# Attention's end in a fused four-layer kernel: the first image's path to the next stage moved among the last two pairs

## Chip, cores and metric

One NeuronCore of a Trainium2 chip runs the whole program. The metric is the device time of one execution in microseconds. Five engines run their own queues in order and meet at semaphores: TensorE (PE; PEld is its weight load), VectorE (DVE), ScalarE (ACT), GpSimd (POOL) and SyncE (SP).

## The reference, cut to what matters

The input has 2 images of 16x16 positions and 64 channels. Four layers follow, each a mixer and an expert layer with a residual and a norm before each. The change touches the second layer: neighbourhood attention (8 heads, 7x7 window) and the norm, router and first products of the expert layer behind it.

```python
x = x + _L1_conv_ref(_ln_c(x), qkv_w, qkv_b, proj_w, proj_b, rpb)
t = _to_tokens(x)
t = t + _L1_ffn_ref(_ln_t(t), Wg, bg, W1, b1, W2, b2)

# _L1_conv_ref, from the scores on
attn = jax.nn.softmax(attn.reshape(b, nh, h, w, k * k), axis=-1)
out = jnp.einsum('bnijac,bniajcd->bnijd', attn, v_nb)
out = out @ proj_w.T + proj_b

# _L1_ffn_ref
gate_logits = xf @ Wg + bg
top_w, top_i = jax.lax.top_k(gate_logits, TOP_K)
top_w = jax.nn.softmax(top_w, axis=-1)
for e in range(E):
    h = jax.nn.gelu(xf @ W1[e] + b1[e], approximate=False)
    out = out + w_dense[:, e:e + 1] * (h @ W2[e] + b2[e])
```

## The kernel before, in words

Each engine has one block of code, and the order in which that block is written is the order of its queue; nothing else schedules the work. Semaphores with counted values join the engines. Work is split by image (`im`, 256 tokens each, two tiles of 128).

Attention runs over eight pairs of heads, `v` = 0 to 7, four for each image. For a pair TensorE makes `scores` (line 1181, two pairs ahead), VectorE adds the bias and takes the maximum (`masked_scores`), ScalarE makes four exponents (L719), VectorE inverts their sums (`inverse_sums`, L1824), GpSimd multiplies the probabilities by them (L524), TensorE transposes them (`probs_turn`, L1207, eight instructions) and ScalarE and VectorE copy one half each out of PSUM (`probs_copy`, L362 and L364). After every second pair TensorE makes the products of two pairs with the values (`values_of_four`, L1223) into bank 7. When an image's four pairs are summed, ScalarE copies bank 7 to `at` (`attended` on ScalarE, L711), TensorE projects it (`attention_out`, L1145), and VectorE adds the residual (`attended` on VectorE, L1831).

Then the expert layer begins: the norm's statistics on VectorE (`norm`, up to L1461), the power on GpSimd (`norm_scale`, L462), the normed rows on VectorE (`normed_rows`, L1469), their transposes on TensorE (`turn`, L790), the copy to `xt` (`turned`, L582 on ScalarE for the first image, L1486 on VectorE for the second), the router's logits (`logits_of`, L1041), the router on VectorE (`router_top`, L1609 to L1632, whose end is called the gap and releases a tanh on ScalarE, L687), and `hidden` (L1052 and L1054, four pairs of matmuls into banks 1 to 4). Each bank of hidden products gets a Gelu on ScalarE (L666), `down` (L1067) multiplies them by the second weights. `hidden(1, im, p)` for `p` > 0 may write a bank only when the Gelu of that bank is done:

```python
if j >= 4:
    pe.wait_ge(hid_ready, base + j - 2)
```

`experts(1, 0)` on TensorE makes `attention_out(1)` between its first two hidden blocks, then the second image's norm follows, whose transposes are `turn(3, 1)` inside `experts(1, 0)`, behind `hidden(1, 0, 2)`. ScalarE holds one table of functions at a time; `preload_act_table` (L731 for this stage) changes it from the exponent's to the Gelu's.

## Time and profile before

| what | value |
|---|---|
| time, median of 3 runs | 285.53 us (282.74 to 286.88) |
| the profiled execution, its own time | 285.91 us |
| its span, first to last instruction | 283.6 us |
| mean granted TensorE clock | 0.987 |
| TensorE busy | 264.6 us, 93% of the span |
| VectorE busy | 221.6 us, 78% |
| ScalarE busy | 157.2 us, 55% |
| GpSimd busy | 128.8 us, 45% |
| chain that ended last | PE 51%, DVE 26%, issue 11%, ACT 6%, POOL 4% |

All instants in this document count from the first instruction of the span. The profiled execution takes 2.3 us more than its span, and it is one execution: its time can be set against the three others. A busy TensorE is not a fast one: the granted clock says at which rate it worked (1.00 is 2.4 GHz, 0.50 is 1.2 GHz). A wait in brackets behind a row is the idle time of that engine just before the row, with the engine and line that ended it.

### The profile page before, as it was taken

Reading aid. Unit: us, or ns where it says so; the run is one execution under the profiler, and the core shown is the slowest. Engines: PE = TensorE matmul, PEld = TensorE weight load, DVE = VectorE, ACT = ScalarE, POOL = GpSimd, SP = SyncE. Lnnn points to the kernel's source line nnn. Section 1 sums busy time; section 2 is a strip of 40 time slices with the busy share of each in tenths; the row PEclk is TensorE's granted clock in tenths of the full one; section 3 lists DMA queues with packets and bytes.
Section 4 is the critical chain, followed back from the end, with each engine's and each line's share of the span. In section 5 each row is a group of like instructions: output and inputs, shape, how many; then the busy total and the mean of one; then the engine's idle time right before and its main releaser. Section 6 shows DMA issues by size and latency. Waiting matters only on the chain.

```text
span 283.6 us, 5079 instructions
## 1 busy us (share of the span) xinstructions
PE 264.6 (93%) x1804; PEld 139.2 (49%) x1817; DVE 221.6 (78%) x591; ACT 157.2 (55%) x355; POOL 128.8 (45%) x93
## 2 busy tenths in 40 slices
PE   8999999899999999899999898799999899999993
PEld 2442323222223456555556577565556655665661
DVE  3426999999999998998776986444768547899774
ACT  2346656555555654555575689456851558544451
POOL 4401899999999997662100445200001000000165
PEclk9999999999999999999999999959999999999999
DMA  5995000000000000003300000000000000000000
GB/s 150 285 395 227 2 0 0 3 0 1 2 1 0 0 2 0 2 0 97 128 2 1 1 2 0 2 2 0 1 3 0 0 2 1 2 0 2 1 0 19
DMA packets 5290, 9.50 MB, mean 34 GB/s; under 512 B 2721, under 2 KB 3425, under 8 KB 5010
## 3 DMA queue, kind: packets, MB, share of 16 engines
q1 hardware_dynamic: 5266, 9.19, 9.6%
q8 instruction: 14, 0.23, 0.4%
q14 instruction: 10, 0.08, 0.1%
HBM read 9.06 MB, written 0.13 MB: 32 GB/s over the span
## 4 chain that ended last, share of the span: by engine, by line
PE 51%; DVE 26%; issue 11%; ACT 6%; POOL 4%; POOLq 0%; DVEq 0%; ACTq 0%
DVE arena L1583 12%; PE ps L1052 7%; PE ps L1067 7%; DVE arena L1546 4%; PE ps L982 3%; PE ps L826 3%; PE ps L1349 3%; PE ps L910 2%; ACT arena L719 2%; PE ps L784 2%; PE ps L790 2%; PE ps L1304 2%; PE ps L1085 2%; PE ps L970 2%; PE ps L904 2%
## 5 line engine op out<-in xcount | busy, mean ns | idle before, releaser
L509 POOL TENSOR_TENSOR arena<-arena 128x1024 f32<-128x1024 f32 x31 | 72.5, 2358 | 11.7 <-DVE arena L1583 11.6
L1583 DVE TENSOR_TENSOR_SCAN arena<-ps,arena 128x1024 f32<-128x1024 f32 x32 | 72.5, 2280 | 0.6 <-ACT ps L629 0.5
L462 POOL TENSOR_TENSOR rstd<-ve,mhalf 128x2 f32<-128x2 f32 x14 | 9.9, 705 | 95.7 <-DVE ve L1461 88.2
L635 ACT ACTIVATE ps<-ps,aneg 128x510 f32<-128x510 f32 x48 | 29.7, 657 | 14.5 <-PE ps L910 14.4
L1546 DVE TENSOR_TENSOR arena<-ps,arena 128x1024 f32<-128x1024 f32 x26 | 31.1, 1201 | 0.7 <-PE ps L924 0.5
L666 ACT ACTIVATE arena<-ps,cols 128x256 f32<-128x256 f32 x64 | 25.7, 473 | 10.1 <-PE ps L1054 7.1
L910 PE MATMUL ps<-arena 32*128 32x510 f32 x96 | 27.5, 635 | 1.9 <-DVE arena L1546 1.2
L982 PE MATMUL ps<-idle 128*128 128x512 bf16 x97 | 26.5, 381 | 1.6 <-issue 1.4
L1052 PE MATMUL ps<-xt,arena 64*128 64x256 f32 x64 | 20.5, 437 | 1.3 <-ACT arena L666 1.2
L924 PE MATMUL ps<-arena 32*128 32x512 f32 x76 | 21.2, 634 | 0.0
L1054 PE MATMUL ps<-xt,arena 64*128 64x256 f32 x64 | 20.6, 439 | 0.0
L982 PEld LDWEIGHTS ps<-idle 128*128 128x128 bf16 x108 | 8.1, 99 | 23.5 <-issue 18.6
L629 ACT ACTIVATE ps<-ps,aneg 128x255 f32<-128x255 f32 x32 | 12.3, 448 | 10.3 <-PE ps L904 10.3
L1067 PE MATMUL ps<-arena 128*64 128x256 f32 x128 | 17.9, 402 | 0.0
L1349 PE MATMUL ps<-xt,arena 64*128 64x256 f32 x64 | 16.5, 392 | 0.7 <-DVE arena L1924 0.7
L666 ACT ACTIVATE arena<-ps,b1f 128x256 f32<-128x256 f32 x32 | 12.7, 473 | 7.6 <-PE ps L1054 7.1
L1690 DVE SCALAR_TENSOR_TENSOR x<-ps,ww,x 128x64 f32<-128x64 f32 x56 | 11.8, 276 | 6.1 <-PE ps L1085 6.1
L1350 PE MATMUL ps<-xt,arena 64*128 64x256 f32 x64 | 16.5, 392 | 0.0
L524 POOL TENSOR_TENSOR arena<-arena,rrec 128x704 f32<-128x704 f32 x8 | 11.1, 1381 | 11.2 <-DVE rrec L1824 11.2
L768 ACT ACTIVATE arena<-ps 128x512 f32<-128x512 f32 x16 | 9.5, 596 | 11.2 <-PE ps L1350 11.2
L910 PEld LDWEIGHTS ps<-arena 32*128 32x128 f32 x96 | 7.7, 183 | 16.4 <-DVE arena L1546 9.3
L719 ACT ACTIVATE arena<-arena,nmx 128x176 f32<-128x176 f32 x32 | 13.7, 433 | 3.2 <-DVE nmx L1819 3.2
(213 smaller groups left out, 575.5 us busy)
## 6 DMA issues: line engine op xcount, KB each, us to landing
arena<-in_w SPq DMA_DIRECT2D x5, 512.0 KB, 5.8
bias<-in_rpb SPq DMA_DIRECT2D x1, 1408.0 KB, 8.4
w<-in_w SPq DMA_DIRECT2D x2, 512.0 KB, 6.2
arena<-in_w SPq DMA_DIRECT2D x1, 1024.0 KB, 11.3
arena<-in_w_conv SPq DMA_DIRECT2D x1, 576.0 KB, 3.9
w_bc<-in_w_bc SPq DMA_DIRECT2D x1, 512.0 KB, 6.2
c<-in_c SPq DMA_DIRECT2D x1, 336.0 KB, 5.4
arena<-in_spread SPq DMA_DIRECT2D x1, 256.0 KB, 6.4
```

The lines of the kernel that those rows point to most:

```text
L509: pool.tensor_tensor(hc_of(i), states_of(i), token_row(i, 1), ALU.mult).then_inc(hc_done, 1)
L635: act.activation(a, a, ACT.Exp, scale=aneg[:, q:q + 1]).then_inc(exp_done, 1)
L666: act.activation(hid[:, j], bank(1 + j % 4)[:, 0:HALF], func, bias=b1).then_inc(hid_ready, 1)
L910: pe.matmul(dst, spread[rows_, m], src, start=True, stop=True).then_inc(dspread, 1)
L924: last = pe.matmul(bank(input_bank(i) + s), spread[rows_, m], dd[rows_, i // PAIRS_PER_DIR, 1], start=True, stop=True)
L982: pe.matmul(bank(6), idle[:, 0:P], idle[:], start=False, stop=False, skip_group_check=True)
L1052: pe.matmul(bank(1 + j % 4)[:, 0:HALF], w1_block(f, blk), img(xt[0:CH], im), start=True, stop=True)\
L1054: pe.matmul(bank(2 + j % 4)[:, 0:HALF], w1_block(f, blk + 2), img(xt[CH:P], im), start=True, stop=True)\
L1067: last = pe.matmul(ps[o:o + CH, 5 + p % 2, 0:HALF], w2[f][:, 4 * p + 2 * (q % 2) + q // 2], hid[:, j], start=(q < 2), stop=(q >= 2), skip_ ...
L1349: pe.matmul(bank(a)[:, o:o + HALF], w1_block(3, j), img(xt[0:CH], im), start=True, stop=True)
L1546: dve.tensor_tensor(states_of(i), inputs if i < WHOLE else segments(inputs), token_row(i, 0), ALU.mult).then_inc(mul_done, 1)
L1583: dve.tensor_tensor_scan(h, decay_banks(i).rearrange("p s l -> p (s l)"), h, 0.0, ALU.mult, ALU.add).then_inc(scan_done, 1)
```

## The change

No instruction is added or removed, apart from waits; several stand in another place of their engine's queue.

- ScalarE: `attended(0)` goes from pair 6 to pair 5, the table load from behind `attended(1)` to the place behind the last exponents, `turned(3)` ahead of the last `probs_copy`, and `attended(1)` behind the fourth Gelu of the next stage.
- TensorE: `attention_out(0)` follows `probs_turn(5)`; `turn(3, 0)` stands between the last two `probs_turn`; logits and `hidden(1, 0, 0)` come ahead of the last `values_of_four`; `attention_out(1)` follows `hidden(1, 0, 1)`.
- VectorE: `attended(0)` and `norm(3, 0)` go ahead of the last `inverse_sums`, `normed_rows(3, 0)` ahead of the last two `probs_copy`.
- GpSimd: `norm_scale(3, 0)` goes ahead of the last pair's normalisation.

```diff
--- before.py
+++ after.py
@@ -519,10 +519,12 @@
             norm_scale(2, 0)
             norm_scale(2, 1)
             for v in range(IMAGES * HEAD_PAIRS):
+                if v == IMAGES * HEAD_PAIRS - 1:
+                    norm_scale(3, 0)
                 pool.wait_ge(inverse, v + 1)
                 w = pr[:, 4 * (v % 4):4 * (v % 4) + 4]
                 pool.tensor_tensor(w, w, spread_last(rrec[:, 4 * v:4 * v + 4], KEYS), ALU.mult).then_inc(normed, 1)
-            for n, im in NORMS[4:-1]:
+            for n, im in NORMS[5:-1]:
                 norm_scale(n, im)
 
             def by_expert(im, q):
@@ -655,6 +657,11 @@
                     o = w1[0][:, 2 * p * P:(2 * p + 2) * P]
                     act.activation(o, o, ACT.Copy, scale=col("ln_g", p)).then_inc(w1_scaled, 1)
 
+            def attended(im):
+
+                act.wait_ge(pv, HEAD_PAIRS * im + HEAD_PAIRS)
+                act.activation(at[:, im], bank(7), ACT.Copy).then_inc(at_sb, 1)
+
             def experts(f, im, func):
                 stage = IMAGES * f + im
                 base = 16 * stage
@@ -663,6 +670,8 @@
                     p, q = divmod(j, 4)
                     blk = 4 * p + 2 * (q % 2) + q // 2
                     b1 = b1f[:, blk:blk + 1] if f == 0 else col(f"b1_{f}", blk)
+                    if stage == 2 and j == 4:
+                        attended(1)
                     act.activation(hid[:, j], bank(1 + j % 4)[:, 0:HALF], func, bias=b1).then_inc(hid_ready, 1)
                     if j == (5 if stage == 0 else 1):
                         second_gate(f, im)
@@ -705,11 +714,6 @@
                     act.activation(img(kf[:, a], im), bank(7 if im else 4)[:, HALF * a:HALF * a + HALF], ACT.Identity,
                                    bias=col("k_b", a)).then_inc(k_sb, 1)
 
-            def attended(im):
-
-                act.wait_ge(pv, HEAD_PAIRS * im + HEAD_PAIRS)
-                act.activation(at[:, im], bank(7), ACT.Copy).then_inc(at_sb, 1)
-
             keys(0)
             for v in range(IMAGES * HEAD_PAIRS):
                 act.wait_ge(negmax, v + 1)
@@ -720,15 +724,14 @@
                                    accum_out=rsum[:, unit:unit + 1]).then_inc(prob, 1)
                 if v == 1:
                     keys(1)
-                if v == 6:
+                if v == HEAD_PAIRS + 1:
                     attended(0)
+                if v == IMAGES * HEAD_PAIRS - 1:
+                    act.preload_act_table(ACT.Gelu)
                 if v >= 1:
                     probs_copy(act, 2 * v - 2)
+            turned(3)
             probs_copy(act, 2 * IMAGES * HEAD_PAIRS - 2)
-            turned(3)
-            attended(1)
-
-            act.preload_act_table(ACT.Gelu)
             experts(1, 0, ACT.Gelu)
             experts(1, 1, ACT.Gelu)
 
@@ -1100,11 +1103,11 @@
                 n = LN_OF_FFN[f]
                 stage = IMAGES * f + im
                 got(f"wr_{f}", f"w2_{f}", f"w1_{f}")
-                if im == 0:
+                if im == 0 and stage != 2:
                     hidden(f, 0, 0)
+                hidden(f, im, 1)
                 if stage == 2:
                     attention_out(1)
-                hidden(f, im, 1)
                 if f == 2:
                     position_count(im)
                 down(f, im, 0)
@@ -1271,19 +1274,22 @@
                     scores(v + 2)
                 if v == 1:
                     projected_values(1)
-                if v == HEAD_PAIRS + 2:
-                    attention_out(0)
                 if v == HEAD_PAIRS + 1:
                     pe.wait_ge(v_sb, 2)
                 if v and v % 2 == 0:
                     if v == HEAD_PAIRS + 2:
                         pe.wait_ge(at_sb, 1)
                     values_of_four(v - 2)
+                if v == IMAGES * HEAD_PAIRS - 1:
+                    turn(3, 0)
                 probs_turn(v)
-            values_of_four(IMAGES * HEAD_PAIRS - 2)
-            turn(3, 0)
+                if v == HEAD_PAIRS + 1:
+                    attention_out(0)
             turned(3, 0)
             logits_of(1, 0)
+            got("wr_1", "w2_1", "w1_1")
+            hidden(1, 0, 0)
+            values_of_four(IMAGES * HEAD_PAIRS - 2)
 
             def involution_hidden(im):
 
@@ -1864,12 +1870,12 @@
                         xb, src = with_bias(im)
                         mark(dve.tensor_tensor(xb, src, pr_b, ALU.add))
                 probs_copy(dve, 2 * (v - 2) + 1)
-            inverse_sums(IMAGES * HEAD_PAIRS - 1)
-            probs_copy(dve, 2 * (IMAGES * HEAD_PAIRS - 2) + 1)
             attended(0)
             norm(3, 0)
+            inverse_sums(IMAGES * HEAD_PAIRS - 1)
+            normed_rows(3, 0)
+            probs_copy(dve, 2 * (IMAGES * HEAD_PAIRS - 2) + 1)
             probs_copy(dve, 2 * (IMAGES * HEAD_PAIRS - 1) + 1)
-            normed_rows(3, 0)
             router_top(1, 0)
             attended(1)
 
```

The queue of TensorE at the end of attention before; `turn` is L790, the last products with the values L1223, the logits L1041, hidden L1052 and L1054, the projection L1145:

```order
L1207 MATMUL ps<-ident,arena 88x128 [waits pt_sb_dve]
L1207 MATMUL ps<-ident,arena 88x128 x3
L1223 MATMUL ps<-arena,vz_all 32x128 [waits pt_sb_dve,pt_sb_act]
L1223 MATMUL ps<-arena,vz_all 32x128 x15
L790 MATMUL ps<-ident,xn 128x128 [waits ln_ready] x2
L1041 MATMUL ps<-wr_1,xt 128x8 [waits xt_sb_act]
L1041 MATMUL ps<-wr_1,xt 128x8
L1052 MATMUL ps<-xt,arena 128x256 [waits l_w1_1,l_w2_1,l_wr_1]
L1054 MATMUL ps<-xt,arena 128x256
L1052 MATMUL ps<-xt,arena 128x256
L1054 MATMUL ps<-xt,arena 128x256
L1145 MATMUL ps<-w_pr,arena 128x64 [waits logits_read,at_sb]
```

The same place now (line numbers are larger by 3):

```order
L793 MATMUL ps<-ident,xn 128x128 [waits ln_ready] x2
L1210 MATMUL ps<-ident,arena 88x128 [waits pt_sb_act,normed]
L1210 MATMUL ps<-ident,arena 88x128 x3
L1210 MATMUL ps<-ident,arena 88x128 [waits pt_sb_dve]
L1210 MATMUL ps<-ident,arena 88x128 x3
L1044 MATMUL ps<-wr_1,xt 128x8 [waits xt_sb_act]
L1044 MATMUL ps<-wr_1,xt 128x8
L1055 MATMUL ps<-xt,arena 128x256 [waits l_w1_1,l_w2_1,l_wr_1]
L1057 MATMUL ps<-xt,arena 128x256
L1055 MATMUL ps<-xt,arena 128x256
L1057 MATMUL ps<-xt,arena 128x256
L1226 MATMUL ps<-arena,vz_all 32x128 [waits pt_sb_dve,pt_sb_act]
```

The transposes of the first image's norm stand ahead of the last pair's, and the products with the values behind the first hidden block.

ScalarE from the exponents of pair 6 on (pairs are counted from 0), before; L711 is `attended`, L582 `turned`, L731 the table load:

```order
L719 ACTIVATE arena,rsum<-arena,nmx 128x176 x3
L711 ACTIVATE arena<-ps 128x512 [waits pv]
L362 ACTIVATE arena<-ps 88x512 [waits pv,pt_ps]
L719 ACTIVATE arena,rsum<-arena,nmx 128x176 [waits pt_ps,negmax]
L719 ACTIVATE arena,rsum<-arena,nmx 128x176 x3
L362 ACTIVATE arena<-ps 88x512 [waits pv,pt_ps] x2
L582 ACTIVATE xt<-ps 128x256 [waits xt_ps_0]
L711 ACTIVATE arena<-ps 128x512 [waits pv]
L731 ACT_TABLE_LOAD
L666 ACTIVATE arena<-ps,cols 128x256 [waits hid_ps] x2
```

The same place now, from the exponents of pair 5 on:

```order
L723 ACTIVATE arena,rsum<-arena,nmx 128x176 x3
L663 ACTIVATE arena<-ps 128x512 [waits pv]
L362 ACTIVATE arena<-ps 88x512 [waits pv,pt_ps]
L723 ACTIVATE arena,rsum<-arena,nmx 128x176 [waits pt_ps,negmax]
L723 ACTIVATE arena,rsum<-arena,nmx 128x176 x3
L362 ACTIVATE arena<-ps 88x512 [waits pv,pt_ps]
L723 ACTIVATE arena,rsum<-arena,nmx 128x176 [waits pt_ps,negmax]
L723 ACTIVATE arena,rsum<-arena,nmx 128x176 x3
L730 ACT_TABLE_LOAD
L362 ACTIVATE arena<-ps 88x512 [waits pv,pt_ps]
L584 ACTIVATE xt<-ps 128x256 [waits xt_ps_0]
L362 ACTIVATE arena<-ps 88x512 [waits pv,pt_ps]
```

`attended(0)` has moved up past four exponents and a copy, and the table load past two copies, `turned` and `attended(1)`, which stands further down now.

VectorE from the last pass of the attention's loop on, before; L1831 is `attended(0)`, L1469 the normed rows:

```order
L364 COPY arena<-ps 88x512 [waits pv,pt_ps]
L1824 RECIPROCAL rrec<-rsum 128x4 [waits prob]
L364 COPY arena<-ps 88x512 [waits pv,pt_ps]
L1831 TENSOR_TENSOR x<-arena,ps 128x128 [waits dve_step,apr_ps]
L1452 BN_STATS stats<-x 128x6 [waits resid]
L1452 BN_STATS stats<-x 128x6
L1455 BN_AGGR mv<-stats 128x2 [waits dve_step]
L1455 BN_AGGR mv<-stats 128x2
L1461 TENSOR_SCALAR ve<-mv 128x2 [waits dve_step]
L364 COPY arena<-ps 88x512 [waits pv,pt_ps]
L1469 TENSOR_SCALAR xn<-x,mv,rstd 128x128 [waits rstd_ready]
L1469 TENSOR_SCALAR xn<-x,mv,rstd 128x128
```

The same place now (line numbers larger by 6):

```order
L1830 RECIPROCAL rrec<-rsum 128x4 [waits prob]
L364 COPY arena<-ps 88x512 [waits pv,pt_ps]
L1837 TENSOR_TENSOR x<-arena,ps 128x128 [waits dve_step,apr_ps]
L1458 BN_STATS stats<-x 128x6 [waits resid]
L1458 BN_STATS stats<-x 128x6
L1461 BN_AGGR mv<-stats 128x2 [waits dve_step]
L1461 BN_AGGR mv<-stats 128x2
L1467 TENSOR_SCALAR ve<-mv 128x2 [waits dve_step]
L1830 RECIPROCAL rrec<-rsum 128x4 [waits prob]
L1475 TENSOR_SCALAR xn<-x,mv,rstd 128x128 [waits rstd_ready]
L1475 TENSOR_SCALAR xn<-x,mv,rstd 128x128
L364 COPY arena<-ps 88x512 [waits pv,pt_ps] x2
```

The addition and the statistics no longer stand behind the last reciprocal and a copy, and both copies stand behind the normed rows. On GpSimd one power (L462, 128x2) now stands between the seventh and the eighth normalisation (L524).

## Rows read from the trace of the kernel before

**Rows 1.** The page: granted TensorE clock in 40 slices, tenths.

```profile
PEclk9999999999999999999999999959999999999999
```

**Rows 2.** Windows: stretch, length, busy PE, PEld, DVE, ACT, POOL (count), clock, DMA.

```profile
178.80:183.40 4.60, 2.54 (x43) 1.87 (x42) 2.94 (x10) 1.24 (x4) 1.38 (x2) 1.00 0.00 0
184.20:190.90 6.70, 6.70 (x30) 4.55 (x30) 3.39 (x19) 4.28 (x10) 0.70 (x1) 0.50 0.01 2
191.10:220.00 28.90, 28.10 (x185) 16.91 (x182) 20.00 (x94) 15.08 (x36) 2.19 (x3) 1.00 0.00 1
222.00:225.50 3.50, 2.42 (x18) 1.62 (x20) 2.09 (x13) 2.13 (x7) 0.32 (x1) 1.00 0.00 0
```

**Rows 3.** Timeline of TensorE: start, length (us), instruction, count, wait before, releaser.

```profile
175.70 1.10 PE L1145 MATMUL ps<-w_pr,arena 128*128 128x64 f32 x8 [0.60 <-ACT arena L711]
...
179.53 1.08 PE L1207 MATMUL ps<-ident,arena 128*88 128x128 f32 x8 [0.71 <-POOL arena L524]
181.48 1.08 PE L1223 MATMUL ps<-arena,vz_all 88*32 88x128 f32 x32 [0.87 <-DVE arena L364]
...
183.40 0.61 PE L1041 MATMUL ps<-wr,xt 128*128 128x8 f32 x4 [0.47 <-ACT xt L582]
183.94 0.66 PE L1052 MATMUL ps<-xt,arena 64*128 64x256 f32 x1
...
185.83 1.97 PE L1145 MATMUL ps<-w_pr,arena 128*128 128x64 f32 x8
...
191.32 0.48 PE L1052 MATMUL ps<-xt,arena 64*128 64x256 f32 x1
...
192.39 0.44 PE L790 MATMUL ps<-ident,xn 128*128 128x128 f32 x2
192.75 1.08 PE L1067 MATMUL ps<-arena 128*64 128x256 f32 x8
```

**Rows 4.** Timeline of ScalarE, same stretch.

```profile
172.88 0.59 ACT L362 ACTIVATE arena<-ps 88x512 f32<-88x512 f32 x1 [0.57 <-PE ps L1207]
...
175.07 0.58 ACT L711 ACTIVATE arena<-ps 128x512 f32<-128x512 f32 x1
...
183.85 1.28 ACT L731 ACT_TABLE_LOAD   x1
185.15 0.84 ACT L666 ACTIVATE arena<-ps,cols 128x256 f32<-128x256 f32 x2
...
185.97 0.84 ACT L666 ACTIVATE arena<-ps,cols 128x256 f32<-128x256 f32 x2
```

**Rows 5.** Timeline of VectorE, same stretch.

```profile
175.44 0.66 DVE L364 COPY arena<-ps 88x512 f32<-88x512 f32 x1
...
179.47 0.27 DVE L1831 TENSOR_TENSOR x<-arena,ps 128x128 f32<-128x128 f32 x1
...
180.65 0.69 DVE L364 COPY arena<-ps 88x512 f32<-88x512 f32 x1
181.42 0.60 DVE L1469 TENSOR_SCALAR xn<-x,mv,rstd 128x128 f32<-128x128 f32 x2
...
185.65 0.17 DVE L1632 TENSOR_REDUCE m<-d 128x2 f32<-128x16 f32 x1
...
189.81 0.60 DVE L1469 TENSOR_SCALAR xn<-x,mv,rstd 128x128 f32<-128x128 f32 x2 [0.81 <-POOL rstd L462]
```

**Rows 6.** Timeline of GpSimd, same stretch.

```profile
178.12 1.36 POOL L524 TENSOR_TENSOR arena<-arena,rrec 128x704 f32<-128x704 f32 x1 [1.16 <-DVE rrec L1824]
180.69 0.70 POOL L462 TENSOR_TENSOR rstd<-ve,mhalf 128x2 f32<-128x2 f32 x1 [1.21 <-DVE ve L1461]
```

**Rows 7.** VectorE by line (least, median, most ns, starts); GpSimd's timeline.

```profile
L1515 DVE TENSOR_SCALAR arena<-ident,cols x2: 1159/1226/1294, 10.3 to 10.5; 128x128 f32<-128x128 f32 x2
...
L1591 DVE TENSOR_TENSOR arena<-arena x2: 679/1144/1610, 128.1 to 129.6; 128x512 f32<-128x512 f32 x2
...
9.76 1.80 POOL L480 MEMSET vz_all<- 88x2048 f32 x1 [3.75 <-DVE arena L1503]
```

## What the change should do, predicted from these rows

> **What bounds the kernel now.** I began with the page's slices. TensorE is busy for 93% of the span (table above), and the row of the granted clock holds one digit that is not 9, a 5 in the slice that begins at 184.3 us [rows 1]. So TensorE's order of work sets the time, and one place in it has two faults at once: shortly before that slice the engine has holes, and in it the clock is at half. The windows give both their size: from 178.8 to 183.4 us TensorE is busy 2.54 of 4.60 us at full clock; from 184.2 to 190.9 us it is busy all the time at a granted clock of 0.50, the lower of its two levels, 1.2 instead of 2.4 GHz; from 191.1 us on it is back at 1.00 [rows 2]. This is the end of the attention stage and the start of the expert layer behind it, which is where the change lies.
>
> Next the order of time on TensorE through that place [rows 3]: it waits 0.60 us before the projection of the first image (175.70), 0.71 us before the last pair's transposes (179.53), 0.87 us before the last products with the values (181.48) and 0.47 us before the logits (183.40). A block of four matmul pairs of `hidden` takes 1.89 us where the clock is down (183.94 to 185.83) and 1.07 us where it is up (191.32 to 192.39). The same stretch on ScalarE, VectorE and GpSimd [rows 4 to 6] says who holds these waits. I measure the change at one landmark, the transposes of the second image's norm, `turn(3, 1)`, which start at 192.39 us [rows 3]. Behind them both kernels have the same rows and TensorE is the bound again (28.10 busy of 28.90 us [rows 2]), so what is won by then should reach the end one for one.
>
> **Part 1, the projection of the first image.** ScalarE's copy `attended(0)` goes one pair earlier, into a gap of 0.57 us that ends at 172.88 us [rows 4]; its products are finished by then, so it costs at most the few hundredths by which its 0.58 us exceed the gap. `attention_out(0)` then follows `probs_turn(5)`, which ended at 175.70 - 0.60 = 175.10 us [rows 3], and ends at 176.20. VectorE is free at 175.44 + 0.66 = 176.10 us [rows 5]. From its addition (179.47) to GpSimd's power (180.69) were 1.22 us, from there to the normed rows (181.42) 0.73 us, and these take 0.60 us [rows 5, 6]. From 176.22 us that gives the power at 177.45, the rows from 178.18 to 178.78 and the transposes `turn(3, 0)` at 178.8 us, which so far stand behind the last products with the values.
>
> **Part 2, the last pair.** Without `attended(0)` ahead of them ScalarE's last exponents end half a microsecond earlier (the copy's 0.58 us [rows 4], less the overlap of neighbours). This buys nothing: GpSimd now has the power ahead of the last normalisation, so that begins at 177.45 + 0.70 = 178.15 us, where it began at 178.12 before [rows 6]. What is queued behind the new wait on GpSimd is this normalisation, and TensorE waits for it. TensorE, whose blocks since 175.1 us all come 0.6 us earlier, is through with `probs_turn(6)` at 178.2 us, waits for `turn(3, 0)` and then for the normalisation until 179.5 us, as before.
>
> Here comes the one cost that is new. The two instructions for the normed rows read and write SBUF, and they are released by the same power behind which GpSimd goes on with the normalisation. In the trace the nearest case is a pair of the same operation (128x128 f32, SBUF to SBUF) which took 1.16 and 1.29 us instead of 0.3 while a memset ran on GpSimd from 9.76 for 1.80 us; likewise a VectorE product took 1.61 us beside GpSimd and 0.68 us alone [rows 7]. So either the rows wait for the normalisation (they then end near 180.0 us, and the last transposes, queued behind `turn(3, 0)`, start near 180.5 instead of 179.55: +1.0 us; the four statistics instructions, now beside the normalisation of pair 6, can add up to 0.4), or the normalisation waits for the rows (+0.5 us), or neither (0). Both are released by one event and the rows are short; I take +0.45 us and keep 0 to 1.4. The Trainium skill ("SBUF — State Buffer", Who interferes with whom) says of this case that a VectorE instruction in a two-port mode and a GpSimd instruction exclude each other for a whole instruction, and that the one issued first wins. By that rule the delay is one of the two ends, not something between; the two rows above agree with the exclusion.
>
> The table load (1.28 us, the next activation 1.30 us after its start [rows 4]) moves from 183.85 to 177.4 us. It ends at 178.7, and the copy of pair 6 behind it ends at 179.3, under the normalisation, so it costs nothing; without that cover it would push the last transposes one for one. The Trainium skill ("ScalarE: Activation LUTs", What ACT_TABLE_LOAD costs) gives 2.66 us for a switch of the set, a drain of 1.38 us included. By that figure, an estimate, the copy would end at 180.6 and the transposes be 0.6 us later than I take. The trace shows no such drain: the activation behind the load starts 1.30 us after it [rows 4].
>
> **Part 3, what follows the last transposes.** With the 0.45 us, `probs_turn(7)` runs from 180.0 to 181.05 us. The logits' operand lies ready, so `logits_of` comes at once (0.54 us, to 181.6), then `hidden(1, 0, 0)` (1.07 us, to 182.7), then the products with the values (1.08 us, to 183.8) [rows 3]. TensorE waited 0.87 us ahead of these; now VectorE's copy, which ended 0.7 us behind the transposes (180.65 + 0.69 against 180.6 [rows 3, 5]), ends at 181.8 us, under the hidden products. Of `hidden(1, 0, 1)` the second pair needs the fourth Gelu. ScalarE does two, then waits for the router: its gap was ready 1.81 us after the logits ended (184.01 to 185.82 [rows 3, 5]), now at 183.4. From that to the end of the fourth Gelu are 0.99 us (185.82 to 185.97 + 0.84 [rows 4, 5]), thus 184.4. Then `attended(1)`, 0.58 us [rows 4], to 185.0, `attention_out(1)` at full clock 1.10 us [rows 3], to 186.15, and the way from its end to the normed rows, 2.61 us (187.80 to 190.41 [rows 3, 5]), to 188.8. TensorE has `down` and `hidden(1, 0, 2)` in the meantime (1.08 + 1.07 us, to 188.3), so the norm is last by half a microsecond. The landmark is at 188.8 us.
>
> **The sum.** 192.4 - 188.8 = 3.6 us; span 283.6 - 3.6 = 280.0 us, and with the 2.3 us by which the profiled execution (285.91) exceeds its span, 282.3 us. The profiled execution lies 0.4 us above the median of the three runs (285.53). What the 3.6 us are made of matters: were the clock up in the old order, the landmark would stand at about 189.5 us (hidden to 185.0, projection to 186.1, the second hidden block behind the fourth Gelu (186.8) to 187.35, `down` to 188.4, `hidden` to 189.5). So 2.9 us are the clock and only 0.7 us the order. The lowest of the three runs, 282.74 us, is just what 285.9 - 2.9 gives, which makes it likely that the fall of the clock isn't in every execution. The sum supposes that it stays away now: between 178.2 and 185 us TensorE has holes of about 0.6, 0.8 and 0.4 us, where before it were 0.71, 0.87 and 0.47 us within 3.9 us, with the logits (8 columns) behind them. In another place it went with 2.42 busy of 3.50 us at 1.00 [rows 2], so holes of this size alone don't bring it down.
>
> **The rivals.**
> A. The rows wait for the whole normalisation, the clock stays up: the upper bound of part 2, 1.0 us above the forecast, 283.3 us. For it speaks that GpSimd starts its next instruction without a gap; against it that VectorE was released within 0.03 us (181.42 after 180.69 + 0.70).
> B. The clock falls all the same, only earlier. With the lock of A TensorE has a hole from 178.2 to 180.0 us, longer than any of before. If the fall comes near 180.7 and lasts as long as before (6.8 us), the rest of the transposes, hidden (1.89), the values (twice 1.08) and half of the next hidden block run at half rate: 187.85, projection to 188.9, norm to 191.5. Gain 0.9 us, 285.0 us.
> C. Slower than before: the fall of B, followed by a second one without a return, because the hole and the ends of three waits lie in front of it. Decisive is whether the clock is still down at 187.6 us. Down to 190.9 the projection ends at 190.05 and the landmark is 192.7, 286.2 us; one more stretch of the old length costs half of 4.4 us, 288.4 us.
> D. The load holds ScalarE longer in its new place than the 1.30 us of the old one. It has 0.2 us of cover up to 179.5 us, or 0.7 us where the rows delay the transposes; if it held twice its 1.30 us, the transposes would be 0.6 us late, 282.9 us. The row speaks against it. (The Trainium skill's drain, above, is of this size.)
> E. The change frees more: the Gelu chain and the norm are hidden, and TensorE alone is the bound from the transposes on: 180.6 + 0.54 + 1.08 + 1.08 + four hidden or projection blocks of about 1.07 = 187.6 us, 281.1 us. That the work doesn't move is excluded by the order of the instructions.
>
> **How the numbers follow.** Forecast 0.50 (282.3 us, own range 281.7 to 283.0), A 0.13, B 0.24, C 0.06, D 0.02, E 0.05. Runs of one kernel scatter round the profiled one by 0.4 us (median against profile), which I add at both ends: 281.1 - 0.4 = 280.7 at E, 286.2 + 0.4 = 286.6 at the near end of C; outside lie the far part of C and what I haven't thought of, under 0.15. A 2% change, about what a measurement of this kernel can tell from none, is 5.7 us: 279.8 or 291.2 us. Faster by that would need more than TensorE's own bound gives: 0.08. Slower needs C twice over: 0.04. Within 2%: 0.88.
>
> **What would show it.** In the changed kernel's profile: the granted clock at 1.00 from 180 to 191 us (forecast, A) or 0.50 from about 181 (B, C); the two normed-row instructions at 0.3 us or over 1 us, or a normalisation well over 1.36 us; the last pair's transposes near 180.0 us; the table load at 177.4 us under the last normalisation; the Gelus waiting once, for the router, at 183; `attention_out(1)` at 1.1 us; the transposes `turn(3, 1)` at 188.8 us. The prediction is wrong if the landmark moved by under 2 or over 5 us, or if what it gained is given back behind it.

## The result and the profile after

| what | before | after |
|---|---|---|
| time, median of 20 executions each | 282.92 us (282.47 to 286.88) | 281.79 us (281.45 to 282.24) |
| ratio after to before | | 0.9914, 95% interval 0.9887 to 0.9941 |
| profiled execution | 285.91 us, span 283.6 us, clock 0.987 | 281.84 us, span 280.1 us, clock 1.00 |

The changed kernel is faster by 0.9% in the ratio, and the interval lies clear of 1. The time is inside the predicted range and 0.5 us under the forecast of 282.3 us. But the prediction took any change under 2% as one that a measurement can't tell from none, and its gain of 3.6 us was set against the wrong base: the medians are 1.13 us apart.

The executions of the kernel before come at two levels with nothing between, and every number below has to be read with that. Over the comparisons of this study it ran 101 times, 46 times from 282.3 to 283.1 us and 55 times above 285 us. Of 81 of these executions the mean granted clock is known: it is 0.995 to 1.00 in the 34 at the low level (median 282.6 us, span 280.6) and 0.977 to 0.988 in the 47 at the high one (median 285.7 us, span 283.8; ten of these, with a clock of at most 0.982, took 286.6 to 287.4 us). So the fall of the clock that the profile before shows [rows 1, 2] comes in about every second execution and costs 3.1 us there. The profiled execution was one with it, and so were two of the three whose median was given. Against an execution without it the change saves 0.8 us (282.6 to 281.8), against one with it 3.9 us. A median over both levels depends on which of them has the majority; in the table above 12 of 20 were low. That is also why the ratio of 0.9914 isn't that of the two medians (0.9960): it lies near that of the means, 281.75 to 284.08 us, and holds the price of the falls as well.

First the page of the changed kernel, the granted clock in 40 slices, which answers to [rows 1]:

```profile
PEclk9999999999999999999999999999999999999999
```

And the windows, columns as in [rows 2]; the third begins 1.2 us ahead of the landmark, where that of 28.90 us there began 1.3 us ahead of it:

```profile
178.80:183.40 4.60, 3.78 (x54) 3.05 (x54) 3.55 (x12) 2.48 (x6) 0.68 (x1) 1.00 0.00 0
184.20:190.90 6.70, 6.10 (x44) 3.77 (x46) 3.51 (x19) 4.20 (x11) 0.70 (x1) 1.00 0.01 2
187.40:216.30 28.90, 27.77 (x180) 16.64 (x180) 21.14 (x99) 14.94 (x36) 2.89 (x4) 1.00 0.00 1
```

TensorE is busy 3.78 of the 4.60 us in which it was busy 2.54, and the clock is at 1.00, the level of 2.4 GHz, throughout. Behind the landmark it is as full as before (27.77 us, with a wait of 0.34 us before the landmark in it, against 28.10). TensorE's timeline (start, length, instruction, wait before) shows where its holes are now:

```profile
174.27 1.04 PE L1210 MATMUL ps<-ident,arena 128*88 128x128 f32 x8
175.15 1.00 PE L1148 MATMUL ps<-w_pr,arena 128*128 128x64 f32 x8
176.46 1.08 PE L1226 MATMUL ps<-arena,vz_all 88*32 88x128 f32 x32 [0.30 <-DVE arena L364]
177.47 1.07 PE L1210 MATMUL ps<-ident,arena 128*88 128x128 f32 x8
179.62 0.59 PE L793 MATMUL ps<-ident,xn 128*128 128x128 f32 x2 [1.08 <-DVE xn L1475]
180.04 1.07 PE L1210 MATMUL ps<-ident,arena 128*88 128x128 f32 x8
180.95 0.51 PE L1044 MATMUL ps<-wr,xt 128*128 128x8 f32 x4
...
182.45 1.08 PE L1226 MATMUL ps<-arena,vz_all 88*32 88x128 f32 x32
...
184.46 0.48 PE L1055 MATMUL ps<-xt,arena 64*128 64x256 f32 x1 [0.30 <-ACT arena L675]
...
185.09 1.10 PE L1148 MATMUL ps<-w_pr,arena 128*128 128x64 f32 x8
...
188.61 0.58 PE L793 MATMUL ps<-ident,xn 128*128 128x128 f32 x2 [0.34 <-DVE xn L1475]
189.13 1.08 PE L1070 MATMUL ps<-arena 128*64 128x256 f32 x8
```

The projection follows `probs_turn(5)` without a wait, and the products behind it wait 0.30 us for VectorE's copy, where the projection waited 0.60 us before. The three holes of 0.71, 0.87 and 0.47 us [rows 3] have become one of 1.08 us, and there is no other until 184.16 us. It is VectorE's normed rows that hold it, not GpSimd's normalisation. The last pair's transposes start 0.42 us behind those of the norm, at 180.04. VectorE's timeline, and GpSimd's, say why:

```profile
178.19 1.63 DVE L1475 TENSOR_SCALAR xn<-x,mv,rstd 128x128 f32<-128x128 f32 x2 [0.41 <-POOL rstd L462]
...
181.15 0.69 DVE L364 COPY arena<-ps 88x512 f32<-88x512 f32 x1 [0.73 <-PE ps L1210]
...
183.27 0.17 DVE L1638 TENSOR_REDUCE m<-d 128x2 f32<-128x16 f32 x1
...
188.21 0.60 DVE L1475 TENSOR_SCALAR xn<-x,mv,rstd 128x128 f32<-128x128 f32 x2 [0.81 <-POOL rstd L462]
```

```profile
177.45 0.70 POOL L462 TENSOR_TENSOR rstd<-ve,mhalf 128x2 f32<-128x2 f32 x1 [0.28 <-DVE ve L1467]
178.12 1.36 POOL L526 TENSOR_TENSOR arena<-arena,rrec 128x704 f32<-128x704 f32 x1
```

The two rows took 1.63 us beside the normalisation and 0.60 us where GpSimd was idle (188.21); the normalisation took its usual 1.36 us. Of the two rows the first took 1.37 us and ended at 179.56 us, 0.08 us behind the normalisation (GpSimd's spans are rough); the second took 0.33 us. So the first waited, and neither was slowed over its whole length. ScalarE:

```profile
177.58 1.28 ACT L730 ACT_TABLE_LOAD   x1
178.88 0.59 ACT L362 ACTIVATE arena<-ps 88x512 f32<-88x512 f32 x1
...
182.12 0.84 ACT L675 ACTIVATE arena<-ps,cols 128x256 f32<-128x256 f32 x2 [0.85 <-PE ps L1057]
183.48 0.20 ACT L696 ACTIVATE th<-m 128x2 f32<-128x2 f32 x1 [0.52 <-DVE m L1638]
183.59 0.82 ACT L675 ACTIVATE arena<-ps,cols 128x256 f32<-128x256 f32 x2
```

The table load ends 0.6 us before the normalisation (178.86 against 179.48), the copy behind it at 179.47, and ScalarE waits 0.52 us for the router before its third and fourth Gelu.

The start-up of an execution shifts all instants by up to 0.6 us, so the landmark, `turn(3, 1)`, is counted below from the start of pair 5's transposes, which no edit reaches: 18.34 us before (192.39 - 174.05), 14.34 us after (188.61 - 174.27). That is a gain of 4.00 us at the landmark, where 3.6 were forecast. How much of the 4.00 us is the clock and how much the order, the two traces don't tell, and that was the first thing to test.

### The profile page after: what moved, and what is told of

Its sections match the earlier page's. It is cut to its first block, busy times and chain, and to the rows that moved or that the text cites. A ratio compares the mean times of both kernels' runs of the same rounds, so it can differ in the third digit from the quotient of the medians.

```text
span 280.1 us, 5082 instructions
## 1 busy us (share of the span) xinstructions
PE 261.5 (93%) x1804; PEld 137.4 (49%) x1817; DVE 222.8 (80%) x591; ACT 157.2 (56%) x355; POOL 128.8 (46%) x93
## 4 chain that ended last, share of the span: by engine, by line
PE 47%; DVE 30%; issue 11%; ACT 5%; POOL 4%; DMA 1%; POOLq 0%; DVEq 0%; ACTq 0%
DVE arena L1589 12%; PE ps L1070 6%; PE ps L1055 6%; DVE arena L1552 4%; PE ps L985 3%; PE ps L829 3%; PE ps L1355 3%; PE ps L913 2%; PE ps L793 2%; PE ps L1310 2%; PE ps L1088 2%; PE ps L973 2%; ACT arena L675 2%; PE ps L907 2%; PE ps L1318 2%
## 5 line engine op out<-in xcount | busy, mean ns | idle before, releaser
L462 POOL TENSOR_TENSOR rstd<-ve,mhalf 128x2 f32<-128x2 f32 x14 | 9.9, 705 | 93.1 <-DVE ve L1467 85.6
L1055 PE MATMUL ps<-xt,arena 64*128 64x256 f32 x64 | 19.0, 407 | 1.6 <-ACT arena L675 1.5
L1057 PE MATMUL ps<-xt,arena 64*128 64x256 f32 x64 | 19.1, 408 | 0.0
L1070 PE MATMUL ps<-arena 128*64 128x256 f32 x128 | 17.3, 392 | 0.0
L1355 PE MATMUL ps<-xt,arena 64*128 64x256 f32 x64 | 16.4, 392 | 0.7 <-DVE arena L1930 0.7
L1356 PE MATMUL ps<-xt,arena 64*128 64x256 f32 x64 | 16.5, 392 | 0.0
```

The source lines that it names most:

```text
L1055: pe.matmul(bank(1 + j % 4)[:, 0:HALF], w1_block(f, blk), img(xt[0:CH], im), start=True, stop=True)\
L1057: pe.matmul(bank(2 + j % 4)[:, 0:HALF], w1_block(f, blk + 2), img(xt[CH:P], im), start=True, stop=True)\
L1070: last = pe.matmul(ps[o:o + CH, 5 + p % 2, 0:HALF], w2[f][:, 4 * p + 2 * (q % 2) + q // 2], hid[:, j], start=(q < 2), stop=(q >= 2), skip_ ...
L1355: pe.matmul(bank(a)[:, o:o + HALF], w1_block(3, j), img(xt[0:CH], im), start=True, stop=True)
```

## The experiments

The theory at the start: the fall of the clock follows the holes, costs 2.9 us where it comes, and the order is worth the rest; the rival: the change itself is worth more (or less), and the clock only shows what else went. Each median below is of the executions of that kernel, the ratio is against the executions of the kernel before on the same chip, those with the fall and those without it, and a wait of TensorE is called a hole. Where a kernel has no fall, its median is best held against 282.6 us.

**1. The kernel before with its holes filled.** TensorE gets six idle matmuls, nothing else is changed.

```diff
+                if v == IMAGES * HEAD_PAIRS - 1:
+                    keep_warm(2, 1)
                 probs_turn(v)
+            keep_warm(3, 1)
             values_of_four(IMAGES * HEAD_PAIRS - 2)
             turn(3, 0)
+            keep_warm(1, 1)
             turned(3, 0)
```

> The kernel before with six idle matmuls (128x512 bf16) put into the three holes of TensorE at the end of attention: two ahead of the last pair's transposes, three ahead of the last products with the values, one ahead of the logits; nothing else changes. Theory (the slow third of the executions of before is the fall of the clock, and the holes bring it on): no execution above 284 us, median 282.7 us like the faster executions of before, the granted clock at 1.00 from 180 to 191 us, and turn(3, 1) at about 189.5 us instead of 192.4. Rival (the fall has another cause, or the 2.9 us come from something else): a third of the executions still near 286 us, or a median above 283.5 us because the idle matmuls push the real ones.

Measured: 282.57 us (282.39 to 282.83, 12 executions), ratio 0.9951 (0.9916 to 0.9985), the granted clock 0.996 or more in each. Its windows around the place, and the landmark with the row behind it:

```profile
178.00:184.00 6.00, 5.24 (x61) 3.54 (x60) 2.96 (x11) 2.35 (x5) 2.03 (x2) 1.00 0.00 0
...
184.00:191.00 7.00, 6.88 (x52) 4.11 (x50) 4.58 (x26) 6.32 (x15) 0.70 (x1) 1.00 0.01 2
```

```profile
173.91 1.04 PE L1207 MATMUL ps<-ident,arena 128*88 128x128 f32 x8
...
189.43 0.44 PE L790 MATMUL ps<-ident,xn 128*128 128x128 f32 x2
189.79 1.08 PE L1067 MATMUL ps<-arena 128*64 128x256 f32 x8
```

All twelve executions stand at the low level of the kernel before. So filling the holes takes the fall away and gains nothing else; the ratio under 1 is the price of the falls in the kernel before. The landmark is 15.52 us behind pair 5's transposes, against 18.34 with the fall: the clock is 2.82 us, the order of the change 15.52 - 14.34 = 1.18 us. Of the 1.18, 0.16 are in the landmark itself: the changed kernel's transposes start at the first normed row and wait for the second within (0.58 us long, to the next row 0.52), where before both lay ready (0.44, to the next row 0.36). The `down` behind them comes 15.88 and 14.86 us after pair 5's transposes, 1.02 us earlier, and the medians differ by 0.78 us.

**2. Only TensorE's order, in the kernel before.** The last products with the values go behind the first hidden block; projection, norm, table load and the other engines stay.

```diff
                 probs_turn(v)
-            values_of_four(IMAGES * HEAD_PAIRS - 2)
             turn(3, 0)
             turned(3, 0)
             logits_of(1, 0)
+            got("wr_1", "w2_1", "w1_1")
+            hidden(1, 0, 0)
+            values_of_four(IMAGES * HEAD_PAIRS - 2)
```

> The kernel before with only TensorE's order changed behind the last transposes: turn(3, 0), logits and hidden(1, 0, 0) ahead of the last products with the values; ScalarE, VectorE and GpSimd as before, so the table load still stands behind attended(1). Theory (the new order on TensorE pays only together with the earlier table load and the later attended(1)): ScalarE copies the values at 185.6, loads the table until 187.5, and the fourth Gelu ends at 189.3 instead of 186.8; turn(3, 1) at 191.9, time 285.2 us, 2.4 us above the faster executions of before. Rival (the order of TensorE is what gains): about 282.0 us or less.

Measured: 288.86 us (287.86 to 289.57, 4), ratio 1.0175 (1.0107 to 1.0243). TensorE and then the windows:

```profile
181.67 0.58 PE L790 MATMUL ps<-ident,xn 128*128 128x128 f32 x2 [1.22 <-DVE xn L1471]
182.73 1.01 PE L1041 MATMUL ps<-wr,xt 128*128 128x8 f32 x4 [0.47 <-ACT xt L582]
...
188.53 1.94 PE L1145 MATMUL ps<-w_pr,arena 128*128 128x64 f32 x8 [0.92 <-ACT arena L711]
```

```profile
184.00:191.00 7.00, 6.07 (x50) 4.52 (x50) 1.68 (x11) 3.29 (x7) 0.00 (x0) 0.50 0.00 0
...
192.00:196.00 4.00, 4.00 (x20) 1.95 (x16) 1.21 (x6) 2.24 (x6) 0.45 (x1) 0.50 0.00 0
196.00:198.00 2.00, 2.00 (x16) 0.89 (x12) 0.98 (x6) 1.33 (x4) 0.00 (x0) 0.89 0.00 0
```

The sign was expected, the size not: moving the products away from their wait leaves a larger one, 1.22 us, since the first image's norm now follows the transposes at once and isn't ready. The clock fell in all four executions (mean 0.971 to 0.982), and in the profiled one it was at 0.50 from the logits until past 196 us, twice as long as in [rows 2], with one more wait of 0.92 us in it. This is the long stay at half rate of rival C, which did not come in the changed kernel: the order of TensorE alone is worse than nothing. The expectation for a clock that stays up was 285.2 us; since it fell every time, no run shows how much of the 6.3 us above 282.6 is the order by itself.

**3. The changed kernel with the products in their old place.**

```diff
+            values_of_four(IMAGES * HEAD_PAIRS - 2)
             turned(3, 0)
             logits_of(1, 0)
             got("wr_1", "w2_1", "w1_1")
             hidden(1, 0, 0)
-            values_of_four(IMAGES * HEAD_PAIRS - 2)
```

> The changed kernel with one thing undone: the last products with the values stand ahead of the wait for the copied rows, the logits and hidden(1, 0, 0) again. Theory (the gain of the order is that the logits, and with them the router and the Gelus, start earlier): a hole of 0.8 us opens ahead of the values, logits start at 182.9 instead of 180.95, the tanh at 185.5, turn(3, 1) at 190.4 instead of 188.6; time 283.6 us, 1.8 us above the changed kernel, a little above the faster executions of before. If the clock falls in the new hole some executions lie 3 us higher. Rival (the gain comes from the earlier first projection and norm): not over 282.2 us.

Measured: 283.42 us (283.33 to 285.22, 10), ratio 0.9991 (0.9949 to 1.0033), landmark at 16.31 us (190.15 - 173.84).

```profile
179.19 0.58 PE L793 MATMUL ps<-ident,xn 128*128 128x128 f32 x2 [1.07 <-DVE xn L1475]
...
181.55 1.08 PE L1226 MATMUL ps<-arena,vz_all 88*32 88x128 f32 x32 [0.87 <-DVE arena L364]
...
184.82 0.45 PE L1055 MATMUL ps<-xt,arena 64*128 64x256 f32 x1 [0.58 <-ACT arena L675]
...
186.00 0.48 PE L1055 MATMUL ps<-xt,arena 64*128 64x256 f32 x1 [0.48 <-ACT arena L675]
```

With the products first, the logits, the router and the Gelus come later, and TensorE waits 0.87 us for VectorE's copy and 1.06 us for Gelus. The edit costs 1.97 us at the landmark and 1.63 us in the median. Without the late products the rest of the change gains nothing in order: 283.4 us stand against 282.6 us of the kernel before where its clock stayed up. One execution of ten, at 285.22 us and a clock of 0.983, had the fall.

**4. The changed kernel with the first image's path at its old places** (projection, norm, transposes and the power, on all engines); order of logits, hidden and values, and the table load, stay as changed. TensorE's part of the edit:

```diff
-                if v == IMAGES * HEAD_PAIRS - 1:
-                    turn(3, 0)
                 probs_turn(v)
-                if v == HEAD_PAIRS + 1:
-                    attention_out(0)
+            turn(3, 0)
             turned(3, 0)
```

> The changed kernel with the first image's projection, norm and transposes at their old places on all four engines; kept are the early table load, the logits and hidden(1, 0, 0) ahead of the last products with the values, and the later attended(1). Theory (only the early norm lets the last transposes be followed at once by the logits; without it TensorE has holes of 1.2 and 0.5 us): turn(3, 0) 2.1 us after it in the changed kernel, logits 1.8 us later, turn(3, 1) 1.8 us later, 283.6 us where the clock stays up, and since the holes are as large as those of before it falls in many executions, then about 286.5 us. Rival (the table load and TensorE's order carry the gain): under 282.5 us.

Measured: 287.78 us (284.97 to 289.26, 10), ratio 1.0107 (1.0055 to 1.0159), granted clock 0.972 to 0.992. The profiled execution is the shortest of the ten, with the highest of these clocks, and even in it the clock was at 0.50 from 183.2 to 186.5 us; so the fall was in each. TensorE and then the windows:

```profile
179.56 1.05 PE L1208 MATMUL ps<-ident,arena 128*88 128x128 f32 x8 [1.05 <-ACT arena L362]
181.63 0.59 PE L791 MATMUL ps<-ident,xn 128*128 128x128 f32 x2 [1.03 <-DVE xn L1472]
```

```profile
184.00:186.00 2.00, 2.00 (x24) 1.22 (x24) 0.89 (x6) 1.49 (x5) 0.00 (x0) 0.50 0.00 0
186.00:188.00 2.00, 2.00 (x32) 1.32 (x24) 0.00 (x0) 0.59 (x2) 0.00 (x0) 0.86 0.04 8
```

The second of its two expected cases came, and more. There is a wait of a new kind in it: the last transposes wait for ScalarE's copy, which stands behind the table load (load at 177.53, copy from 178.82 to 179.41), 0.34 us longer than for the normalisation in [rows 3]. So the early table load is no free edit by itself; in the changed kernel only the norm's transposes ahead of these cover it. Experiments 3 and 4 together say that neither half of the change gains alone. The early norm without the late products gives 283.4 us, mostly at full clock; the late products without the early norm give 287.8 us, for they leave holes of 1.03 and 0.47 us in front of the logits, and the clock falls behind them every time.

**5. The changed kernel with the table load directly ahead of the first Gelu.**

```diff
-                if v == IMAGES * HEAD_PAIRS - 1:
-                    act.preload_act_table(ACT.Gelu)
...
             probs_copy(act, 2 * IMAGES * HEAD_PAIRS - 2)
+            act.preload_act_table(ACT.Gelu)
             experts(1, 0, ACT.Gelu)
```

> The changed kernel with the load of the Gelu's table behind the last copy of the probabilities, directly ahead of the first Gelu, instead of behind the last exponents. Theory (in the changed kernel the Gelus wait for the router, not for the table): load from 181.3 to 182.6 us, first Gelu at 182.6 instead of 182.1, second done at 183.4, the tanh at 183.5 as before; no change, 281.8 us within 0.2 us. Rival (the earlier load is a gain of its own): the 0.5 us by which the first Gelu is late reach the end, 282.3 us; by the drain of 1.38 us that the Trainium skill (ScalarE: Activation LUTs, What ACT_TABLE_LOAD costs) adds to a load, 283.2 us or more.

Measured: 281.78 us (281.36 to 282.09, 12), ratio 0.9909 (0.9872 to 0.9947), landmark 14.34 us, the same as the changed kernel to the hundredth. ScalarE:

```profile
180.86 1.28 ACT L733 ACT_TABLE_LOAD   x1
182.15 0.84 ACT L675 ACTIVATE arena<-ps,cols 128x256 f32<-128x256 f32 x2
183.05 0.20 ACT L696 ACTIVATE th<-m 128x2 f32<-128x2 f32 x1
```

The Gelus start 1.29 us after the load and end before the router's gap opens (183.05), which held them anyway. Between these two places the table load, one of the named parts of the change, is worth nothing here. The Trainium skill ("ScalarE: Activation LUTs", What ACT_TABLE_LOAD costs) adds a drain to the load, 2.66 us in all; the loads, in three places (183.85, 177.58 and 180.86 us), show 1.29 to 1.30 us to the next activation, and the last of them starts 0.02 us behind the copy ahead of it (180.25 + 0.59). So no drain is seen on either side, and the measurement decides for the lower number.

**6. GpSimd waits for the normed rows before the last normalisation.**

```diff
                     norm_scale(3, 0)
+                    pool.wait_ge(ln_ready, TPI * norm_no(3, 0) + 2 * TPI)
                 pool.wait_ge(inverse, v + 1)
```

> The changed kernel with one wait more on GpSimd: the last pair's normalisation starts only when the normed rows of the first image are written. Theory (the rows took 1.63 us because GpSimd's normalisation held them off, and the two can't run together in either order): the two row instructions take 0.60 us together, the normalisation still 1.36 us but starts 0.7 us later, turn(3, 0) 0.8 us earlier, the last transposes 0.2 us later than in the changed kernel; 282.0 us. Rival (the 1.63 us are a property of the rows there and not of GpSimd): rows still 1.6 us, the last transposes 1.3 us later, 283.1 us.

Measured: 281.90 us (281.53 to 282.99, 12), ratio 0.9902 (0.9863 to 0.9942), landmark 14.59 us. VectorE, GpSimd and TensorE:

```profile
177.81 0.60 DVE L1476 TENSOR_SCALAR xn<-x,mv,rstd 128x128 f32<-128x128 f32 x2 [0.41 <-POOL rstd L462]
```

```profile
178.49 1.36 POOL L527 TENSOR_TENSOR arena<-arena,rrec 128x704 f32<-128x704 f32 x1 [0.72 <-DVE xn L1476]
```

```profile
178.21 0.58 PE L794 MATMUL ps<-ident,xn 128*128 128x128 f32 x2
179.91 1.07 PE L1211 MATMUL ps<-ident,arena 128*88 128x128 f32 x8 [1.11 <-POOL arena L527]
```

Only the order of the rows and the normalisation was changed, and the rows went from 1.63 to 0.60 us: it was the normalisation that held them off. The norm's transposes come 1.0 us earlier and the last pair's 0.25 us later (6.02 against 5.77 us behind pair 5's). It is the exclusion that the Trainium skill ("SBUF — State Buffer", Who interferes with whom) describes: the engine that issues first has the ports for its whole instruction, and the other waits. The changed kernel's trace agrees for GpSimd in front (first row 1.37 us, second 0.33); the other order, with GpSimd held by the ports, no run here shows, since in this one it waits at a semaphore. Whichever goes first, TensorE loses about the same, because the last pair's transposes need both. One of the twelve executions took 282.99 us with a mean clock of 0.993, where the others had 0.996 to 1.00; a short fall would fit, but it was not profiled.

**7 to 9. The router's tanh later.** The chain of waits of the changed kernel (start, length, what) still passes through the router; between 183.48 and 184.46 us it holds TensorE for 0.30 us by way of the third and fourth Gelu:

```profile
183.27 0.18 DVE m L1638
183.48 0.14 ACT th L696
...
183.94 0.47 ACT arena L675
...
184.46 0.48 PE ps L1055
```

So the tanh goes behind the sixth Gelu (7). In 8 the table load is late as well, now without the wait for the router that covered it in experiment 5. In 9 the copy `attended(1)` moves ahead of ScalarE's wait for the fifth hidden product.

```diff
-                    if j == (5 if stage == 0 else 1):
+                    if j == (5 if stage in (0, 2) else 1):
                         second_gate(f, im)
```

```diff
                 for j in range(16):
+                    if stage == 2 and j == 4:
+                        attended(1)
                     act.wait_ge(hid_ps, base + j + 1)
```

> The changed kernel with one number changed: in this stage the tanh of the router's gap stands behind the sixth Gelu instead of the second. Theory (after the change the Gelus wait 0.5 us for the router, and through them the second image's projection): the third and fourth Gelu follow the second at once and end at 183.8 instead of 184.4, the projection starts 0.6 us earlier, turn(3, 1) at 188.05 instead of 188.6; 281.2 us. Rival (the norm or TensorE hides that wait already, or the router's weights come late): 281.8 us, no change.

> The kernel with the later tanh and, besides, the table load directly ahead of the first Gelu. With the tanh in its old place the later load cost nothing. Theory (it was hidden by the wait for the router, and with that wait gone it isn't): the fourth Gelu 0.45 us later than with the early load, turn(3, 1) 0.4 us later, 281.6 us against 281.2 us. Rival (the early load never matters): the same as the kernel with the later tanh alone.

> The kernel with the later tanh, and ScalarE's copy attended(1) ahead of the wait for the fifth hidden product instead of behind it. In the kernel with the later tanh the copy stood 0.51 us in that wait, though the products with the values were done. Theory (that wait is why the later tanh gave 0.25 us instead of 0.55): the copy follows the fourth Gelu at once, the second projection no longer waits (0.25 us before), turn(3, 1) 0.25 us earlier, 281.2 us against 281.4. Rival (the copy delays the Gelus behind it as much as it helps): no change against the later tanh alone.

| kernel | median (range, executions) | ratio (95%) | landmark |
|---|---|---|---|
| changed kernel, again in the same comparison as 9 | 281.83 (281.41 to 282.12, 12) | 0.9924 (0.989 to 0.9959) | 14.35 |
| 7, tanh later | 281.40 (280.98 to 281.66, 6) | 0.9891 (0.9837 to 0.9945) | 14.09 |
| 8, and table load late | 281.58 (281.24 to 281.79, 12) | 0.9911 (0.9874 to 0.9948) | 14.17 |
| 9, tanh later, copy first | 281.10 (280.70 to 281.57, 12) | 0.9893 (0.9857 to 0.9928) | 13.78 |

Kernels 7 and 8 ran in one comparison, 9 in another, on another chip. The changed kernel ran again beside 9, as its control:

> The changed kernel itself once more, on the same chip as the last variant, as its measure: 281.8 us, no execution above 283 us if the clock never falls in it; the rival, that it falls now and then as in the kernel before, would show executions near 284.5 us.

The second image's projection in kernel 7, in TensorE's timeline:

```profile
184.31 1.10 PE L1148 MATMUL ps<-w_pr,arena 128*128 128x64 f32 x8 [0.25 <-ACT arena L663]
```

The copy ahead of it on ScalarE in kernel 9, and behind that the projection on TensorE:

```profile
183.20 0.60 ACT L663 ACTIVATE arena<-ps 128x512 f32<-128x512 f32 x1
```

```profile
184.13 1.10 PE L1148 MATMUL ps<-w_pr,arena 128*128 128x64 f32 x8
```

Kernel 7 got 0.25 of the 0.55 us expected, since a new wait took the place of the old: the copy for the projection stood behind ScalarE's wait for the fifth hidden product, and the projection waited 0.25 us for it. Kernel 9 takes that wait away and gains 0.57 us at the landmark and 0.7 us in the median over the changed kernel. It is the fastest version of the study. Kernel 8 loses 0.08 us of kernel 7's landmark, where 0.4 were expected. Its fourth Gelu does end 0.46 us later, as expected (9.88 against 9.42 us behind pair 5's transposes), but the copy for the projection waits for the fifth hidden product in kernel 7 anyway (0.51 us), so the load is mostly covered by that wait.

## Why the prediction was right and wrong, point by point

- **The base, wrong: the first of the two steps that failed.** The sum counted the fall of the clock, 2.9 of its 3.6 us, as a part of every execution before, and was set against the profiled execution and the median of three (285.91 and 285.53 us), both with the fall. The prediction saw the sign of it ("likely that the fall of the clock isn't in every execution") and drew nothing from it for the gain. The runs showed the fall in 55 of 101 executions. The changed kernel's own time does not depend on this base, so 282.3 us came out near 281.8; what the change is worth does: 0.8 us against an execution without the fall, 3.9 us against one with it, 1.13 us between the two medians, and not 3.2 (285.53 to 282.3) or 3.6.
- **What a measurement can tell, wrong: the second.** The text took 2%, 5.7 us, as about the least change that can be told from none. The change is under 2%, as it said, but it is told clearly: the interval of the ratio is 0.27% to either side with twenty executions each, and it excludes 1. The forecast and the rivals A, D and E, from 281.1 to 283.3 us, all lay on the faster side of 285.5 us, and all were counted as no change.
- **The clock, right in size.** 2.9 us were read from the trace before, 2.82 us were measured with the holes filled; the unfallen landmark was put at 189.5 us, 15.45 us behind pair 5's transposes, and is at 15.52. In the times the two levels are 3.1 us apart (medians), a little more. That the fall would stay away was right in all 32 executions of the changed kernel, none above 282.3 us.
- **The order, too small at the landmark.** 0.7 us were predicted, 1.18 measured there (1.02 one row later, and 0.8 in the time). The terms, counted from pair 5's transposes: last transposes 5.95 forecast and 5.77 found; the gap 9.35 and 9.17; the fourth Gelu's end 10.35 and 10.14; second projection's end 12.10 and 11.92; landmark 14.75 and 14.34. So 0.2 us came at the last transposes, and 0.2 us behind the projection: the way to the transposes was taken as 2.61 us, to the end of both normed rows, and TensorE starts at the end of the first.
- **The lock, right in price by the wrong route.** The text took +0.45 us as a value between its ends, and had the whole exclusion as rival A at +1.0 us. The exclusion came whole, 1.63 us for the rows, with A's mechanism, and the last transposes moved by 0.49 us only (180.04 for 179.55): they needed the normalisation in any case (it ended at 179.48), and TensorE starts at the first row, not at the second. As said on A, VectorE was released at once (0.04 us after the power's end at 178.15); but GpSimd's next instruction began at 178.12 and VectorE's at 178.19, and the earlier one won.
- **Rivals B and C, not here, but real.** The one hole of 1.08 us brought no fall in the changed kernel. The longer half rate of C is what experiment 2's trace shows, 13.6 us; in experiment 4 it varied, from 3.3 us in the trace to mean clocks of 0.972, as low as experiment 2's.
- **The table load, right.** No cost in its new place; experiment 5 adds that there is no gain either, and experiment 4 what it costs without cover, 0.34 us.
- **Behind the landmark,** the rows stay one for one to 0.2 us: from it to the end of the span 91.21 us before, 91.27 with the holes filled, 91.49 after; 0.16 of that is the row of the transposes itself.

## What to carry to other kernels

Before a profile with a fallen clock is used as the base of a sum, ask in how many executions it falls: here in every second one, and the gain is 0.8 or 3.9 us depending on which is compared. Hold executions of one level against each other, for a median over two levels can move by 3 us with no change at all. And an order that moves one block away from its wait pays only when the block that takes its place is ready. TensorE's order alone made the kernel 1.7% slower in the ratio, the change without the earlier norm 1.1% slower; both together gained 0.9%, of which 0.3% (0.8 us) is left against an execution without the fall.

## What the runs showed of the hardware

- **What TensorE did before the clock fell**, with holes counted from 177 to 184 us, and how often it fell:

| kernel | holes, us | executions with the fall |
|---|---|---|
| before | 0.71, 0.87, 0.47 | 55 of 101 |
| 2, values last, old norm | 0.71, 1.22, 0.47 | 4 of 4 |
| 4, norm late | 1.05, 1.03, 0.47 | 10 of 10 |
| 3, values first, early norm | 1.07, 0.87 (and 0.58, 0.48 behind 184 us) | 1 of 10 |
| changed | 1.08 | 0 of 32 |
| 1, holes filled | 0.28, 0.22, 0.26 | 0 of 12 |

  A single wait of over a microsecond went by without a fall; three waits of 0.47 us and more, the last of them ahead of the logits with their eight columns, brought one in every second execution or in all. Two such waits and two more behind 184 us, in experiment 3, brought one in ten. The wait of 0.60 us before the first projection (175.70 us in [rows 3]) stands ahead of these in the kernels before, 1, 2 and 4; in 1 it stayed, and no fall came. Experiments 5 to 9, with one hole of 1.07 to 1.11 us, had no execution above 283 us in 54. No run separates the number of holes from their sum, their place or the logits behind them, so the cause within these stays open.
- Once down, the clock came back late, and not after the same time: [rows 2] show 6.7 us at 0.50 with TensorE busy all the time, experiment 4's trace 3.3 us (183.2 to 186.5), also busy throughout, experiment 2's 13.6 us (182.8 to 196.4) with waits in it.
- Six small idle matmuls in the waits took the fall away in 12 of 12 executions. They cost no measurable time: 282.57 us against 282.6 us of the kernel before where its clock stayed up.
- Two VectorE instructions of 0.3 us (`TENSOR_SCALAR`, 128x128 f32, SBUF to SBUF) took 1.63 us here, released by a GpSimd instruction behind which GpSimd went on at once with one of 1.36 us; a semaphore that let them go first gave 0.60 us.
